# A vision tower with routed experts: norm statistics before the division, router before the attention turn

**Profile.** The page is one execution under the profiler, slowest core; times in us unless marked ns, Lnnn a source line. Parts: engine busy times, 40 slices in busy tenths (PEclk is TensorE's granted clock), DMA queues, the critical chain, the costliest instruction groups (busy, mean ns, idle before and its releaser), DMA issues. The chain is left out here.

```text
span 1939.5 us, 52619 instructions
## 1 busy us (share of the span) xinstructions
PE 1730.7 (89%) x17731; PEld 1550.5 (80%) x17731; DVE 1470.1 (76%) x3796; ACT 1127.6 (58%) x2261; POOL 1237.7 (64%) x1653
## 2 busy tenths in 40 slices
PE   2699999999999999999999998827999899897995
PEld 2578888888888888888888886617898899897995
DVE  3578889989989979989889986456997455464664
ACT  1257666666666766666666665404555456464663
POOL 3456677888888877888787775440223566573664
PEclk8789999999999999999999998558999999998998
DMA  2445566666666666676666664455222665852661
GB/s 82 115 119 153 158 174 184 201 203 179 201 197 182 201 183 194 200 199 179 203 186 194 200 190 132 142 164 187 83 83 74 233 203 162 309 158 55 183 150 38
DMA packets 156451, 321.62 MB, mean 166 GB/s; under 512 B 40617, under 2 KB 98194, under 8 KB 156204
## 3 DMA queue, kind: packets, MB, share of 16 engines
q1 hardware_dynamic: 130508, 277.68, 48.3%
q0 software_dynamic: 25696, 40.79, 7.7%
HBM read 359.88 MB, written 124.48 MB: 250 GB/s over the span
## 5 line engine op out<-in xcount | busy, mean ns | idle before, releaser
L902 ACT ACTIVATE s_p_k<-psum 100x800 f32<-100x800 f32 (+2 forms) x320 | 240.4, 774 | 104.8 <-PE psum L683 104.6
L1081 DVE TENSOR_REDUCE s_row_max<-psum 100x4 f32<-100x800 f32 (+2 forms) x320 | 281.9, 897 | 16.4 <-PE psum L655 14.7
L1658 POOL DMA_INDIRECT out_rows<-s_c_y,s_c_idx_out x106 | 107.4, 1013 | 231.6 <-DVE s_c_y L1854 205.6
L1296 POOL TENSOR_TENSOR s_rstd<-s_var_eps,s_minus_half 100x2 f32<-100x2 f32 x192 | 138.0, 719 | 174.7 <-DVE s_var_eps L1026 173.5
L1331 POOL TENSOR_SCALAR_AFFINE_SELECT s_p_k<-s_p_k 100x400 f32<-100x400 f32 (+2 forms) x320 | 194.9, 620 | 75.5 <-ACT s_p_k L902 39.5
L177 PE MATMUL psum<-s_w_first 128*100 128x192 f32 x768 | 206.2, 269 | 36.4 <-DVE s_w_first L976 34.0
L179 PE MATMUL psum<-s_w_first 128*100 128x192 f32 x768 | 200.3, 261 | 0.0
L1837 DVE TENSOR_TENSOR s_c_act_lo<-s_c_act,s_c_act_hi 128x512 fp32r<-128x512 f32 x159 | 107.6, 692 | 121.9 <-ACT s_c_act_hi L1812 120.4
L178 PE MATMUL psum<-s_w_first 128*100 128x192 f32 x768 | 199.8, 260 | 0.0
L1805 ACT ACTIVATE s_c_act<-psum,s_c_b 128x256 f32<-128x256 f32 x318 | 133.0, 469 | 108.6 <-DMA s_c_b<-in_b 52.8
L1357 POOL DMA_INDIRECT sorted_rows<-s_packed,s_pos_common x128 | 136.8, 1069 | 78.9 <-issue 55.3
(11 more groups left out here) (274 smaller groups left out, 6082.4 us busy)
## 6 DMA issues: line engine op xcount, KB each, us to landing
s_c_w<-w_parts SPq DMA_DIRECT2D x35, 1536.0 KB
s_c_w<-w_parts SPq DMA_DIRECT2D x35, 1152.0 KB
s_x_in<-in_x SPq DMA_DIRECT2D x64, 600.0 KB, 6.4
s_w_first<-w_parts SPq DMA_DIRECT2D x19, 1536.0 KB
s_u_w<-w_parts SPq DMA_DIRECT2D x19, 1536.0 KB
s_q_stack<-qk_dram SPq DMA_DIRECT2D x384, 75.0 KB, 2.6
s_k_stack<-qk_dram SPq DMA_DIRECT2D x384, 75.0 KB, 2.7
s_c_rows<-sorted_rows SPq DMA_DIRECT2D x53, 452.0 KB, 3.6
```

The costliest lines, as they stand in the source:

```text
L902: ins = act.activation(dst.rearrange("p (s a) q -> p a s q", a=2), t_banks[:, :, at0:at0 + (b - a) * n].rearrange("p a (s q) -> p a s q", ...
L1081: ins = dve.tensor_reduce(rmax[at.u % 2][:, t, 0:HEADS].rearrange("p (a s) -> p a s", a=2)[:, :, a:b], s_banks[:, :, at0:at0 + (b - a) * n ...
L1296: pool.tensor_tensor(rstd[n][:], var_eps[n][:], half[:], ALU.pow).then_inc(root_done[n], 1)
```

**Starting point.**

- median of 3 runs: 1951.33 us (1949.39 to 1954.21)
- the profiled execution, its own time: 1941.3 us
- its span: 1939.5 us
- TensorE matmul busy (PE): 1730.7 us, 89%
- TensorE weight load busy (PEld): 1550.5 us, 80%
- VectorE busy (DVE): 1470.1 us, 76%
- ScalarE busy (ACT): 1127.6 us, 58%
- GpSimd busy (POOL): 1237.7 us, 64%
- 500 to 1100 us: PE, DVE, ACT, POOL busy: 582.8, 538.1, 405.0, 479.8 of 600 us

**Computes.**

```python
h = norm(tokens @ W + b, with class token, + pos) * gamma + beta
h = h + attention(norm(h))            # 12 heads of 16, rotary q and k, causal softmax, projection
n = norm(h)
h = h + experts(n)                    # a "common" and a "unique" set of 4 experts, 192 -> 768 -> 192, GELU
# norm(x) = (x - mean) / sqrt(var + 1e-5)
# each set: softmax router on n, top expert; "unique" only for rows over the common expert's capacity
```

**Modification.** On TensorE, `router` of image 7 is put in front of `att_turn` of image 6. On VectorE, the last two operations of `stats` (negated mean, variance plus epsilon) become a function `moments`. For norms 1 and 3 it is called directly behind `stats`. For norm 2, `stats2` goes in front of `normalise` (the division of the attention result), and `moments2` goes behind `att_lo`. The slots that number the uses of the PSUM banks stay as they are.

```diff
                     scores(i(4), 3)
                     scores_t(i(5), 1)
+                    router(i(7))
                     att_turn(i(6))
-                    router(i(7))
                     qk_turn(i(2), 0)
                     qk_turn(i(2), 1)
...
                     for t in range(2):
                         ins = dve.bn_aggr(mv[n][:, t, :], stat[n][:, t, :])
                     ins.then_inc(mv_done[n], 1)
+
+                def moments(at, n):
+
                     wait(dve, mv_done[n], at, 1, 1)
                     dve.tensor_scalar(neg_mean[n][:], mv[n][:, :, 0], -1.0, None, ALU.mult)
                     dve.tensor_scalar(var_eps[n][:], mv[n][:, :, 1], EPS, None, ALU.add).then_inc(ve_done[n], 1)
...
                     stats(at, 0, xs)
+                    moments(at, 0)
...
                     stats(at, 1, h_new[at.h])
+
+                def moments2(at):
+                    if at is None:
+                        return
+                    moments(at, 1)
...
                     stats(at, 2, h1[at.n % HELD])
+                    moments(at, 2)
...
                     row_max(i(4), 2)
+                    stats2(i(1))
                     normalise(i(6))
-                    stats2(i(1))
                     att_lo(i(6))
+                    moments2(i(1))
                     qk_lo(i(2), 0)
```

**After the run.** The kernel now needs 1.1% more time.

| | before | after |
|---|---|---|
| median | 1950.36 us (4 runs, 1938.71 to 1954.21) | 1970.88 us (4 runs, 1968.05 to 1972.99) |
| span of the profiled execution | 1939.5 us | 1971.2 us |
| PE, DVE, ACT, POOL busy | 1730.7, 1470.1, 1127.6, 1237.7 us | 1740.1, 1445.0, 1126.7, 1229.2 us |
| first to last division (64 images) | 1134.1 us | 1162.9 us |
| one step of the attention stage, median | 17.97 us | 18.36 us |

The ratio is 1.0112, 95% interval 1.0066 to 1.0159: slower by 20.5 us. The two profiled executions differ by 31.7 us, of which the attention stage holds 28.8.

What follows compares the result with a forecast made beforehand. The prediction took the attention loop, some 1,150 us, to keep the tensor engine busy nearly all the time. A cost of 0.4 us x 64 = 26 us, less some slack, gave +22 us: 1973 us, range 1950 to 1992.

Steps and rivals of the forecast that it cites:

- 0.65 us later, less 0.25 us of waits that exist already, makes 0.4 us a step.: Attention loop: router in front of the turn delays the projection up to 0.65 us; less existing waits, x 64 = 26 us.
- The statistics are nearly free in front of the division.: Vector engine: norm 2's first two statistics operations, 0.61 us, fit its 0.74 us idle per step before the division.
- The first move can return at most 16 us.: Vector engine's statistics ahead of the division: at most ends the low part's 0.25 us waits a step, x 64 = 16 us.
- A step takes about 21 us.: Pipelined attention loop: one step takes about 21 us, and 64 images pass, within some 1,150 us of the span.
- Slack behind the projection may take back a few us: Behind the projection: slack of other waits may take back a few of the 26 us, leaving +22 us.
- The way to the other side: Late division or low part holds the tensor engine; chain shortens beyond 0.65 us, 16 us return: 1935 us; faster 0.10.

**Why the prediction was right in its cause and total, and where its steps missed.**

The forecast was 1973 us (1950 to 1992), slower; measured were 1970.88 us, ratio 1.0112 (1.0066 to 1.0159). The direction and the mechanism were right; that the total came within 3 us is in part luck, as two terms that were sized wrong or missing offset each other (see the slack, below).

**Main cause: the router's logits no longer cover the chain behind the attention turn.** That chain has a least length: from the end of the turn's last matmul over ScalarE's high copy (0.49 us) and VectorE's low part (0.57 us) to the projection 1.18 us pass, in each step after and in the shortest ones before (there the median is 1.27, since a late low part or TensorE's own work often held it up). Before, TensorE ran 0.65 us of router and 0.7 us of q/k turn in this time. After, only the q/k turn is left, and TensorE idles 0.50 us in each step. From the first q/k turn to the projection the mean went from 0.91 to 1.35 us, 0.44 x 64 images = 28 us, and the stage from first to last division became 28.8 us longer in the traces. The runs set it apart: with the router's move alone the kernel took 1967.38 us (ratio 1.0095), without it and with VectorE's part alone 1942.99 us (0.9966), and with half of the router behind the turn again 1943.61 us (0.9970). With other matmuls of TensorE (a part of the scores) in the router's old place the wait was gone too, but the kernel took 1956.04 us (1.0058): only half came back, for by the trace the router now stood so early that it had to wait for its own input (it starts 0.14 us behind the end of its copy, before 0.60).

**"0.65 us later, less 0.25 us of waits that exist already, makes 0.4 us a step."** Right: 0.44 us. TensorE idles for 0.50 us of it, and in the kernel before it idled 0.14 us (mean) in the same place. The waits of before are not added to the new one, since the later turn hides what caused them: with the router's move alone VectorE, in its old order, starts the low part 0.03 us behind the high copy in all steps but one, where 0.24 us was the mean before.

**"The statistics are nearly free in front of the division."** Only half right. They filled VectorE's idle time, but they need the first norm's result from GpSimd, whose sum with beta ends as late as 0.03 us before they start. The division's second operation moved from 0.38 to 0.49 us behind the turned output (mean). In the full change this costs nothing to speak of, since the attention turn follows the division by 0.96 us (mean). Without the router's move it does cost: the turn follows by 0.16 us (median) and comes 0.12 us later behind the piece ahead of it (mean), 8 us in 64 steps.

**"The first move can return at most 16 us."** As a bound it held; with the router left in its old place VectorE's part returned 3.7 us (interval of its ratio 0.9936 to 0.9996). The reason given, the length of the statistics, was the wrong one. What held up the low part was one tiny operation, the negated mean of two numbers a row, stretched from 0.169 us to as much as 1.13 us until GpSimd's causal select ended (in 53 of 64 steps, each time ending 0.02 or 0.03 us behind it); behind the low part it takes 0.15 us. In the full change this gain is worth nothing, because the low part waits for a later turn anyway.

**"A step takes about 21 us."** Missed. The step that was read was one of the three longest, with a wait of 2.29 us in it; the median is 17.97 us. The sum used no step length, so no number came from it.

**"Slack behind the projection may take back a few us" (4 us of the sum).** It took back three times that: from the turn of the first norm's rows to the heads of q and k a step is 0.11 us shorter (mean), and from there to their rests 0.08 us, 12 us in 64 steps. The other way went something that was not foreseen, the clock, an estimated 8 us (below). So 28 - 12 + 8 = 24 us, where the medians say 20.5 us and the two traces 28.8 us; the forecast had 26 - 4 = 22 us.

The way to the other side, a faster kernel at 1935 us, needed the division or the low part to be late by more than the router's 0.65 us. Before, the low part was late by 0.35 to 0.68 us, and only in 25 of 64 steps (it ended a wait of TensorE's weight loads in 23 of 50).

**What to carry to other kernels.**

Work that stands between two steps of a chain over several engines is cover. Before such work is moved forward, measure the chain (here 1.18 us) and what is left to cover it (0.7 us); the difference is what the engine then idles in each step (here 0.50 us), even if the moved work is small and nobody waits for its result. How much of it the kernel pays is less sure: with 0.2 us of the wait left it was as fast as with none. Other work may take its place, but then ask whether the moved work's own input is ready at the earlier place.

**What the runs showed of the hardware.**

**A tiny operation can block an engine for as long as another engine's large one.** Over the attention stage (130 to 1240 us) VectorE's negated means of all three norms took (behind the bar: busy us, mean ns, then idle us) in the kernel before, and then with VectorE's part of the change alone:

```profile
L1025 DVE TENSOR_SCALAR s_neg_mean<-s_mv 100x2 f32<-100x2 f32 x179 | 62.6, 350 | 6.1
```

```profile
L1028 DVE TENSOR_SCALAR s_neg_mean<-s_mv 100x2 f32<-100x2 f32 x179 | 30.2, 169 | 4.1
```

179 operations on two numbers a row lost 32 us of VectorE to GpSimd before; in another slot of the step, with the router left in its place, they lose next to nothing. This hangs on what GpSimd does at that moment: in the full change it is the negated mean of the third norm that meets the select, in 46 of 64 steps, and a part of the loss is back:

```profile
L1028 DVE TENSOR_SCALAR s_neg_mean<-s_mv 100x2 f32<-100x2 f32 x177 | 41.3, 233 | 4.1
```

**Waits of 0.5 us in each step go with a granted clock that falls now and then.** Busy time and granted clock of stretches of the full change (from:to, length, busy and instructions of PE, PEld, DVE, ACT, POOL, then the clock, the share of DMA and GB/s):

```profile
401.50:404.90 3.40, 3.40 (x41) 2.99 (x39) 1.57 (x6) 1.09 (x3) 3.16 (x5) 1.00 0.87 259
404.90:408.30 3.40, 2.90 (x21) 2.70 (x19) 2.84 (x9) 3.10 (x7) 1.36 (x3) 0.66 0.88 300
408.30:411.70 3.40, 3.40 (x36) 2.97 (x34) 2.79 (x14) 0.32 (x1) 2.63 (x6) 0.84 0.45 136
```

The fall begins right behind the wait before the projection, and the projection's matmuls behind it take 0.37 instead of 0.25 us:

```profile
405.92 0.45 PE L177 MATMUL psum<-s_w_hi,s_att_t_hi 128*100 128x192 f32 x1 [0.49 <-DVE s_att_t_lo L1110]
...
406.50 0.37 PE L177 MATMUL psum<-s_w_hi,s_att_t_hi 128*100 128x192 f32 x1
...
409.74 0.26 PE L177 MATMUL psum<-s_w_first 128*100 128x192 f32 x1
```

This is TensorE at the lower of its two levels, 1.2 instead of 2.4 GHz, for a part of these stretches, and such a step lasts 19.5 to 19.9 us where its neighbours last 18.0 to 18.9. Between 130 and 1180 us this happened six times in the trace of the full change and five times with the router's move alone, each time within 0.4 us of the start of the projection, and not once where the wait was 0.2 us (router cut in two) or gone (other work behind the turn). At some 1.4 us each the six come to 8 us. In the kernel before it happened three times, each at a longer wait, of 1.05, 2.29 and 1.35 us; with VectorE's part alone it happened twice, at waits of 2.62 and 2.16 us. The granted clock of whole executions points the same way: 0.936 to 0.938 in the four of the full change, 0.937 to 0.941 in the ten with the router's move alone, 0.941 to 0.948 in the ten with the router cut in two and 0.940 to 0.949 in the ten with other work behind the turn; the 25 of the kernel before span 0.935 to 0.947. That the short waits cause the falls was not tested by itself. If they do, it explains a part of why the kernel with the router cut in two got back more than its share of the wait.
